# Reordering quantization, SiLU and the tail in the windows of a BitLinear feed-forward kernel

### What is the reference?

```python
def act_quant(x):
    scale = 127.0 / jnp.clip(jnp.max(jnp.abs(x), axis=-1, keepdims=True), 1e-05)
    return jnp.clip(jnp.round(x * scale), -128, 127) / scale

h = bit_linear(x, w1)                       # 1024 -> 4096, both sides quantized
h = depthwise_conv1d(h.transpose(0, 2, 1), conv_w, conv_b)   # 3 taps along the sequence
h = jax.nn.silu(h.transpose(0, 2, 1))
return bit_linear(h, w2)                    # 4096 -> 1024; act_quant(h) needs max |h| over all 4096

x = _layernorm(x + attn(x)); x = _layernorm(x + ffn(x))
```

### What was edited?

In the loop over octets the quantization of window w is emitted ahead of the convolution of window w+1, so that an octet is quantized before, not after, the previous octet's chunks are convolved. At the end of a window the second SiLU group with its maximum, and ahead of it the scale row and the loads for window w+2, are emitted before the last quarter of the second product (`emit_mm4_c1n1`) and the two tail halves instead of after them. A call of `flush_silu` that had nothing pending is dropped.

```diff
         for oi, ks in enumerate(octets):
             flush_silu()
+            for p in range(ks[0] // 2, (ks[-1] + 1) // 2):
+                emit_quant_pair(w, p, s2_ok, dbg_ok, hq_cnt, hc_last)
             if oi > 0 and w + 1 < nW:
                 for hc in octets[oi - 1]:
                     emit_conv_chunk(w + 1, hc)
-            for p in range(ks[0] // 2, (ks[-1] + 1) // 2):
-                emit_quant_pair(w, p, s2_ok, dbg_ok, hq_cnt, hc_last)
             if oi > 0:
                 emit_mm4_octet(w, octets[oi - 1], hq_cnt, mm4_done)
-        flush_silu()
         if w + 1 < nW:
             for hc in octets[-1]:
                 emit_conv_chunk(w + 1, hc)
@@ -1044,6 +1043,10 @@
         if w + 1 < nW:
             lastB[f"S{(w + 1) % 2}"] = sc.cur("ve")
             lastB[f"yqTw{(w + 1) % 2}"] = sc.cur("pe")
+        if w + 2 < nW:
+            s_oks[w + 2] = emit_sprep(w + 2)
+            win_loads[w + 2] = emit_win_loads(w + 2)
+        flush_silu()
         emit_mm4_c1n1(w, mm4_done)
         emit_tail_c0(w, yld, rh2_ok, mm4_done)
         yld = O("sync", lambda s, w=w: s.dma_start(
@@ -1053,10 +1056,6 @@
         emit_tail_c1(w, yld, rh2_ok, mm4_done)
         lastB["hq"] = sc.cur("pe")
         lastB["S2"] = sc.cur("ve")
-        flush_silu()
-        if w + 2 < nW:
-            s_oks[w + 2] = emit_sprep(w + 2)
-            win_loads[w + 2] = emit_win_loads(w + 2)
         win_loads.pop(w)
         s_oks.pop(w)
```

### What does the profiler show before the change?

How to read it: one execution, slowest core, us unless ns; L and a number is a source line. 1 busy time by engine, 2 the same in 40 slices (tenths; PEclk the granted TensorE clock), 3 DMA queues, 4 the chain that set the end, 5 groups by cost and what they waited for, 6 DMA issues and landing times.

```text
span 4354.1 us, 50755 instructions; the slowest of 8 cores (4333.8 to 4354.1 us)
## 1 busy us (share of the span) xinstructions
PE 2496.0 (57%) x14183; PEld 1436.3 (33%) x14308; DVE 2107.3 (48%) x3999; ACT 1347.0 (31%) x2224; POOL 854.2 (20%) x1073
## 2 busy tenths in 40 slices
PE   3477677777777777824454545545454454545454
PEld 2243344444444444412232222223232222322232
DVE  2355545555555555425444544444444445444444
ACT  0111111111111111114354444435444443544443
POOL 2111100000000000002232233223222322322232
PEclk9788878888888888867777776677677776767777
DMA  6733322222222222050000000000000000000000
GB/s 104 158 100 100 93 64 69 68 71 68 65 67 68 65 65 65 24 183 1 25 1 25 25 11 14 25 25 1 25 25 20 6 25 25 1 25 25 25 1 34
DMA packets 174231, 204.78 MB, mean 47 GB/s; under 512 B 111456, under 2 KB 127872, under 8 KB 172928
## 3 DMA queue, kind: packets, MB, share of 16 engines
q1 hardware_dynamic: 144752, 117.61, 8.9%
q0 software_dynamic: 29200, 83.90, 7.5%
HBM read 159.52 MB, written 58.74 MB: 50 GB/s over the span
## 4 chain that ended last, share of the span: by engine, by line
DVE 35%; PE 22%; ACT 15%; DMA 10%; issue 10%; POOL 3%; another core or an unknown queue 2%; DVEq 2%; ACTq 0%; POOLq 0%; SPq 0%
PE pA L560 11%; ACT ca L786 7%; DVE hc_buf L895 6%; DVE ca L798 6%; PE pB L498 5%; DVE mg L823 5%; DVE htr L780 5%; DMA wtmp<-w 3%; ACT hc_buf L819 3%; ACT i32tr L898 2%; POOL hc_buf L890 2%; ACT hq_sb L902 2%; DVEq L90 2%; DMA kbt<-k 2%
## 5 line engine op out<-in xcount | busy, mean ns | idle before, releaser
L769 PE MATMUL pB<-yqTw,W1T 128*128 128x258 bf16 x2816 | 485.8, 333 | 621.9 <-DVE htr L780 618.9
L498 PE MATMUL pB<-xT_sb,KT 128*128 128x256 bf16 x4096 | 595.4, 295 | 51.2 <-ACT g_sb L507 50.2
L805 POOL TENSOR_TENSOR hc_buf<-ca 128x256 f32<-128x256 f32 x512 | 371.5, 726 | 1215.2 <-DVE ca L798 1179.2
L769 PEld LDWEIGHTS pB<-yqTw,W1T 128*128 128x128 bf16 x2816 | 308.8, 116 | 798.6 <-issue 712.0
L798 DVE SCALAR_TENSOR_TENSOR ca<-htr,cwb_sb,ca 128x256 f32<-128x256 f32 x512 | 248.2, 485 | 582.8 <-ACT ca L786 582.8
L560 PE MATMUL pA<-V_sb,g_sb 128*128 128x512 bf16 x2000 | 468.8, 396 | 7.0 <-issue 5.3
L786 ACT ACTIVATE ca<-htr,cwb_sb 128x256 f32<-128x256 f32 x512 | 306.6, 599 | 527.9 <-DVE htr L780 523.5
L890 POOL TENSOR_TENSOR hc_buf<-hc_buf,S_sb 128x512 f32<-128x512 f32 x256 | 324.3, 1267 | 636.8 <-DVE S_sb L872 601.8
L498 PEld LDWEIGHTS pB<-xT_sb,KT 128*128 128x128 bf16 x4096 | 393.7, 104 | 167.9 <-issue 68.8
L250 POOL DMA_DIRECT2D wtmp<-w x256 | 137.7, 538 | 1534.8 <-DVE wqb L315 1150.3
L507 ACT ACTIVATE g_sb<-pB 128x256 bf16<-128x256 f32 x512 | 195.0, 384 | 754.7 <-PE pB L498 748.9
(11 more groups left out here) (117 smaller groups left out, 2461.5 us busy)
## 6 DMA issues: line engine op xcount, KB each, us to landing
wtmp<-w POOLq DMA_DIRECT2D x256, 256.0 KB, 3.1
x_sb<-x SPq DMA_DIRECT2D x16, 1024.0 KB, 7.7
y_sc<-y_sb SPq DMA_DIRECT2D x16, 1024.0 KB, 5.1
y_win<-y_sc SPq DMA_DIRECT2D x32, 512.0 KB, 3.3
out<-y_win SPq DMA_DIRECT2D x32, 512.0 KB, 2.8
kbt<-k POOLq DMA_DIRECT2D x32, 256.0 KB, 3.8
V_sb<-v POOLq DMA_DIRECT2D x1, 8192.0 KB, 57.0
yqT_sc<-yqT_sb SPq DMA_DIRECT2D x32, 256.0 KB, 2.6
```

The source lines that it names most:

```text
L498: O("tensor", lambda t, ss=ss, j=j, lo=lo, hi=hi: t.matmul(pB[:, lo:hi], KT[:, j * S + 128 * ss: j * S + 128 * (ss + 1)], xT_sb[:, j * TA: ...
L769: r = t.matmul(mp[:, lo:hi], W1T[:, j * H + 128 * hc: j * H + 128 * (hc + 1)], yqTw[wb][:, j * (TW + 2):(j + 1) * (TW + 2)], start=(j == 0 ...
L805: O("gpsimd", lambda g, hc=hc: g.tensor_tensor(hc_buf[:, hc * TW:(hc + 1) * TW], ca[hc % 2][:], ca3[hc % 2][:], ALU.add), W(c2_ok, c3_ok, ...
```

### How long did it take before?

| | before |
|---|---|
| time, median of 3 runs | 4358.09 us (4356.26 to 4363.93) |
| profiled execution | 4355.61 us, span 4354.1 us on the slowest core |
| busy share of the span | PE 57%, VectorE 48%, ScalarE 31%, GpSimd 20% |
| chain that ended last | VectorE 35%, PE 22%, ScalarE 15%, DMA 10%, issue 10%, GpSimd 3% |

### What happened to the run time?

The edit saved 2.1% of the run time.

| | before | after |
|---|---|---|
| time, median | 4363.28 us (10 runs) | 4267.03 us (9 runs) |
| ratio | | 0.9786, 95% interval 0.9762 to 0.981 |
| profiled execution | 4355.61 us, span 4354.1 | 4256.45 us, span 4254.9 |
| first to last start of L831, 15 windows | 2017.5 to 4292.0: 151.63 us each | 2015.2 to 4193.8: 145.24 us each |

The kernel is faster by about 96 us, and the 15 x 6.39 us = 95.9 us by which the windows of the profiled executions got shorter are of that size (their spans differ by 99.2 us).

What follows compares the result with a forecast made beforehand. No engine is full; each window is one serial relay. Middle 39.7 to 36.3 us (3.4 gained) plus end 1.6 gives 5.0 us x 15 = 75 us: 4283 us, 8 in 10 between 4245 and 4325.

Steps and rivals of the forecast that it cites:

- The window is a serial relay, so a piece of it counts by the joints it makes: Second half, 15 windows that also convolve a next one: no engine is full, what counts is which pieces still overlap.
- The second quantized octet directly behind the first costs 6.5 us: Middle of the window: second quantized octet follows the first directly, paced by ScalarE at 1.63 us a pair, 6.5 us.
- Joining the third and fourth convolved octet saves a quantizing octet of 9.1 us less 0.5 of waiting, 8.6: Middle: a quantizing octet between convolved ones costs 9.1 us (11.0 instead of 1.94); about 0.5 where two convolved octets meet.
- The second product between the joined octets might hold them up on TensorE, and GpSimd's products might stretch the maximum by 5.5 us: Slower case: 24 matmuls at 396 ns (9.5 us against 5.8 lead), maximum stretched; 4.2 us lost per window, 4421 us; slower 0.06.
- SiLU ahead of the fourth quantized octet saves 1.3 us: Middle: SiLU with 1.28 us table load, maximum and fourth octet, GpSimd products hidden under SiLU, take 20.2 us, before 21.5.
- The end of the window gains 1.6 us: Window's end: scale row's preparation falls under SiLU, L831 starts near 3078.0, not 3079.58; tail's store and reload stay exposed.

### Why was the prediction right, and where its sizes were off?

The main cause of the gain is the order of quantization and convolution in the loop over octets (an octet is eight chunks of the hidden size; GpSimd's add ends each convolved chunk, and the final maximum opens a window's quantization). Before, three of the four quantized octets each stood between two convolved ones, with 11.08, 22.98 (with SiLU) and 11.08 us from add to add. After, each stands one place further ahead: the second follows the first at the window's start and costs 6.61 us there, and where the fourth stood the third and fourth convolved octets meet, with 1.34 us between their adds. With that part of the change alone a window took 145.36 us in the mean against 151.63 before and 145.24 with the whole change, and the kernel 0.9793 of the time before (0.973 to 0.9857), the whole change's 0.9786 within the interval. With the end of the window alone it took 0.9987 (0.9971 to 1.0004): nothing.

The gain has two halves. With everything changed but SiLU emitted behind the fourth quantized octet, a window took 148.37 us: 3.1 us (47 us over 15 windows) are due to SiLU going first. The 3.3 us that stayed are, by the stretches between the adds, those of the octets that meet (9.74 saved less 6.61 paid); no run had SiLU first without them meeting.

- *The window is a serial relay, so a piece of it counts by the joints it makes* (the prediction's ground): right. The differences of the stretches between the adds add up to the window's (6.56 us in the window shown, 6.39 in the mean of 15), and 15 times the mean is 95.9 of the 96 us.
- *The second quantized octet directly behind the first costs 6.5 us:* 6.61 (18.55 to 25.16 us from the final maximum to the first convolution add). ScalarE paces it, two instructions of 0.72 a pair.
- *Joining the third and fourth convolved octet saves a quantizing octet of 9.1 us less 0.5 of waiting, 8.6:* 9.74, from 11.08 to 1.34 us between two adds. This is a mis-sized term. The 11.0 us ran from the end of one add to the start of the next (11.08 in the trace), and the 1.94 taken off was a distance from start to start; the matching normal gap is 1.21 us, and the octet's price 9.87, of which the joint gave 0.13 back where 0.5 had been allowed for.
- *The second product between the joined octets might hold them up on TensorE, and GpSimd's products might stretch the maximum by 5.5 us* (the way in which the prediction saw the time end slower): neither came. The maximum beside the fourth octet took 7.01 us, as before; the products (2950.96 to 2956.45) were done 0.42 us after its start. The 24 matmuls took 5.5 us rather than 9.5, and VectorE waited 0.23 us behind them, as this timeline of TensorE and VectorE in the kernel after shows (last bracket: idle before, and what ended it):

```profile
2978.63 3.61 PE L914 MATMUL pA<-W2T,hq_sb 128*128 128x512 bf16 x16
...
2982.08 1.89 PE L925 MATMUL pA<-W2T,hq_sb 128*128 128x512 bf16 x8
...
2985.04 0.43 DVE L780 TENSOR_TENSOR htr<-pB,S_sb 128x258 f32<-128x258 f32 x1 [0.23 <-PE pB L769]
```

- *SiLU ahead of the fourth quantized octet saves 1.3 us:* 2.24 (22.98 to 20.74 us from add to add). The mechanism was right, GpSimd's products run under SiLU, and so was the table load that came along. What the prediction does not mention is that VectorE's roundings, the next step of quantizing, then find GpSimd idle: four of them took 2.03 us rather than 4.87, and ScalarE could start 0.69 us after the maximum's end (2963.04 to 2963.73). As ScalarE then takes 1.63 us for each pair of chunks, only the first rounding holds it up, 0.43 us rather than 1.52, which is about what the term missed.
- *The end of the window gains 1.6 us:* 1.25 (31.12 to 29.87; 0.95 in the mean of 15 windows). The tail, 13.0 us for its first half with both transfers and 5.6 for the second, and the maximum's 7 us stand in series on VectorE in either order. But on balance the end gives nothing: the table load that left it stands in the middle (0.99 us there with the end alone changed). The prediction had this load in the stretch with SiLU and so in its sum, but not as the price of the end. With the second SiLU put back behind the tail a window took 144.71 us, not longer than the 145.24 of the change.

The terms off by 1.1 (the joint) and 0.9 (SiLU's stretch), less 0.35 (the end) and 0.1 (the start), make the predicted 5.0 us into the 6.56 of the window shown. With the mean window's 6.39 the predicted 75 us become 96: the time lies 16 us under the 4283 that was forecast and inside the range.

### What carries over to other kernels?

Where engines run in program order and none is full, price an emission order by the joints on one engine, the idle stretches where one group of instructions gives way to the next, all measured alike (end of one instruction to start of the next, at the joint and in the normal run of the group), and put two like stages next to each other where the pipeline between them is already filled. Put a long instruction that one engine waits for (SiLU) ahead of work whose first stage runs elsewhere and needs nothing of it, so that this stage goes under it. Moving a piece ahead of another on the same engine hides nothing unless the engine waits there, and a table load moves along with the order.

### What did the hardware show beside that?

VectorE's rounding L895 (128x512 fp32, in and out of SBUF) is between 0.43 and 1.52 us long in the same kernel. Beside GpSimd's products four of them take 4.87 us from the first's start to the last's end: three between 1.30 and 1.52 us, the last, with no product beside it, 0.43. Behind the products, with GpSimd idle, four take 2.03 us, each 0.43. With SiLU put back behind the quantized octet the 4.87 us were back. The Trainium skill's page "SBUF — State Buffer" (section "SBUF: two separate sides") states that VectorE and GpSimd share a port pair held by one of them for a whole instruction, for VectorE's modes that use two ports; this trace agrees, each of the slow roundings starting 0.03 to 0.25 us after one of GpSimd's products (1.27 us each) and ending about 0.28 us after that product's end. No run here took the products away altogether.
